# Causal attention scores on 64 rows of the array, even heads first and then odd, with three score banks

## What was changed

Score products read 64 rows only (0 to 63 for an even head, 64 to 127 for an odd one), of queries and of keys; the keys are held once, on all 128 rows. A query tile's slots go through all key blocks with the even heads, and then with the odd ones; the row-maximum items take the odd heads first. The transposed scores rotate over three PSUM banks instead of two (five instead of four for the last tile), which the accumulator of the values gives up, as it holds one parity at a time and is copied out once for each. The causal mask, which now has 64 rows to work with, is added by two products, one for each half of the masked block. The masks come as bf16 by DMA, without a cast. The last tile's output steps for the even heads stand half-way through its slots.

```diff
-S1_BUFS, S2_BUFS, P_BUFS = 3, 2, 12
+S1_BUFS, S2_BUFS, P_BUFS = 3, 3, 12
...
-    later = np.where(c[None, :] > c[:, None], np.float32(-1e30), np.float32(0))
-    masks = np.stack([np.eye(P, dtype=np.float32), later, later.T])
+    later = c[None, :] > c[:, None]
+    masks = np.zeros((P, MASK_COLS), np.uint16)
+    for h in (slice(0, STK), slice(STK, P)):
+        masks[h, STK:2 * STK] = np.eye(STK, dtype=bool) * BF16_ONE
+        masks[h, ROW_MASK] = later[0:STK] * BF16_LEAST
+        masks[h, COL_MASK] = later.T[STK:P] * BF16_LEAST
...
-        for j in range(0, PAIRS, n):
-            out += [(p, j, n, 0, kw, 0) for p in range(2)]
+        out += [(p, j, n, 0, kw, 0) for p in (1, 0) for j in range(0, PAIRS, n)]
     else:
         rest = kw - BANK
         n = BANK // rest
-        for j in range(0, PAIRS, n):
-            out += [(p, j + i, 1, 0, BANK, 0) for i in range(n) for p in range(2)]
-            out += [(p, j, n, BANK, rest, 1) for p in range(2)]
+        for p in (1, 0):
+            for j in range(0, PAIRS, n):
+                out += [(p, j + i, 1, 0, BANK, 0) for i in range(n)] + [(p, j, n, BANK, rest, 1)]
     return out
...
-    slots = [[t, kb, p, None, None, None] for t in range(NT) for kb in range(t + 1) for p in range(2)]
+    slots = [[t, kb, p, None, None, None] for t in range(NT) for p in range(2) for kb in range(t + 1)]
...
-        slots[(t + 1) * (t + 2) + 1][4][0].append((t, "copy"))
+        for q in range(2):
+            slots[start[t] + (q + 1) * (t + 1)][4][3].append((t, f"copy{q}"))
...
-            steps = (("turn0", 0, 4), ("norm0", 0, 4), ("turn1", 1, 4), ("norm1", 1, 4), ("turn2", 2, 4),
-                     ("high", 2, 4), ("low", 2, 4), ("project0", 3, 4), ("project1", 3, 4), ("project2", 3, 4),
-                     ("project3", 3, 4), ("stats", 3, 4), ("apply", 4, 0))
+            steps = (("turn0", halfway[t] - enter[t], 4), ("norm0", halfway[t] - enter[t], 4),
+                     ("turn1", 0, 4), ("norm1", 0, 4), ("turn2", 2, 0),
+                     ("high", 2, 0), ("low", 2, 0), ("project0", 3, 0), ("project1", 3, 0), ("project2", 3, 0),
+                     ("project3", 3, 0), ("stats", 3, 0), ("apply", 3, 4))
...
-        S2 = [psum[:, b, :] for b in range(4)]
-        PV, BG = psum[:, 5:7, :], psum[:, 4, :]
+        S2 = [psum[:, b, :] for b in (0, 1, 6)]
+        S2_LAST = [psum[:, b, :] for b in (6, 0, 1, 2, 3)]
+        PV, BG = psum[:, 5, :], psum[:, 4, :]
...
-                    for p in range(2):
-                        r = slice(STK * p, STK * (p + 1))
-                        act.activation(kt[r, p, cols(u)], TR[2][r, 0:P], ACT.Copy).then_inc(kt_ready, 1)
+                    act.activation(kt[:, cols(u)], TR[2][:, 0:P], ACT.Copy).then_inc(kt_ready, 1)
...
-                if step == "copy":
-                    act.wait_ge(pv_done, batch_base[t] + 2 * (t + 1))
+                if step in ("copy0", "copy1"):
+                    q = int(step == "copy1")
+                    act.wait_ge(pv_done, batch_base[t] + (q + 1) * (t + 1))
                     if t:
-                        act.wait_ge(bg_o, 2 * t)
-                    act.activation(o_sb[:], PV, ACT.Copy).then_inc(o_read, 1)
+                        act.wait_ge(bg_o, 2 * (t - 1) + q + 1)
+                    act.activation(o_sb[:, q], PV, ACT.Copy).then_inc(o_read, 1)
...
                 diagonal = k0 + kw == (t + 1) * P
+                r = slice(STK * q, STK * (q + 1))
                 for i in range(nh):
-                    ins = pe.matmul(dst[:, i * kw:(i + 1) * kw], qt[:, j + i, cols(t)], kt[:, q, k0:k0 + kw],
+                    ins = pe.matmul(dst[:, i * kw:(i + 1) * kw], qt[r, j + i, cols(t)], kt[r, k0:k0 + kw],
                                     start=(i == 0), stop=not diagonal, skip_group_check=True)
                 if diagonal:
-                    ins = pe.matmul(dst[:, 0:nh * kw].rearrange("p (h k) -> p h k", h=nh)[:, :, kw - P:kw],
-                                    masks[:, 0, :], masks[:, 1, :].unsqueeze(1).broadcast_to([P, nh, P]),
+                    block = dst[:, 0:nh * kw].rearrange("p (h k) -> p h k", h=nh)[:, :, kw - P:kw]
+                    m = masks[r, ROW_MASK]
+                    pe.matmul(block, masks[r, PICK[0]], m.unsqueeze(1).broadcast_to([STK, nh, P]),
+                              start=False, stop=False, skip_group_check=True)
+                    ins = pe.matmul(block[:, :, STK:P], masks[r, PICK[1]],
+                                    m[:, 0:STK].unsqueeze(1).broadcast_to([STK, nh, STK]),
                                     start=False, stop=True, skip_group_check=True)
                 ins.then_inc(s1_done, 1)
...
             def s2_piece(use, t, kb, p, g):
                 dst = s2_bank(use)
-                if use < last_use + 2:
+                if use < last_use + S2_BUFS:
                     if use >= S2_BUFS:
                         pe.wait_ge(p_ready, use - S2_BUFS + 1)
-                elif use < last_use + 4:
+                elif use < last_use + len(S2_LAST):
                     pe.wait_ge(s1_read, len(s1_order))
                 else:
-                    pe.wait_ge(p_ready, use - 4 + 1)
+                    pe.wait_ge(p_ready, use - len(S2_LAST) + 1)
                 diagonal = kb == t
-                ins = pe.matmul(dst, kt[:, p, cols(kb)], qt[:, 4 * g:4 * g + 4, cols(t)],
+                r = slice(STK * p, STK * (p + 1))
+                ins = pe.matmul(dst, kt[r, cols(kb)], qt[r, 4 * g:4 * g + 4, cols(t)],
                                 start=True, stop=not diagonal, skip_group_check=True)
                 if diagonal:
-                    ins = pe.matmul(dst, masks[:, 0, :], masks[:, 2, :].unsqueeze(1).broadcast_to([P, 4, P]),
+                    block = dst.rearrange("p (h k) -> p h k", h=4)
+                    m = masks[r, COL_MASK]
+                    pe.matmul(block[:, :, 0:STK], masks[r, PICK[0]],
+                              m[:, STK:P].unsqueeze(1).broadcast_to([STK, 4, STK]),
+                              start=False, stop=False, skip_group_check=True)
+                    ins = pe.matmul(block, masks[r, PICK[1]], m.unsqueeze(1).broadcast_to([STK, 4, P]),
                                     start=False, stop=True, skip_group_check=True)
                 ins.then_inc(s2_done, 1)
 
             def values(batch, t, kb, p):
                 pe.wait_ge(p_ready, 4 * batch + 4)
-                if kb == 0 and p == 0 and t:
-                    pe.wait_ge(o_read, t)
+                if kb == 0 and t + p:
+                    pe.wait_ge(o_read, 2 * t + p)
                 for g in range(4):
-                    ins = pe.matmul(PV[VW * g:VW * (g + 1), p, :], vals[:, kb, :],
+                    ins = pe.matmul(PV[VW * g:VW * (g + 1), :], vals[:, kb, :],
                                     probs[:, (4 * batch + g) % P_BUFS, :], start=(kb == 0), stop=(kb == t),
                                     skip_group_check=True)
                 ins.then_inc(pv_done, 1)
```

More of the change, by code:

```diff
@@ L23 @@
 U32 = mybir.dt.uint32
+U16 = mybir.dt.uint16
 ALU = mybir.AluOpType
@@ L65 @@
 PHASES = 4
+BF16_ONE, BF16_LEAST = np.uint16(0x3F80), np.uint16(0xF14A)
+PICK = slice(STK, STK + P), slice(0, P)
+ROW_MASK = slice(3 * STK, 5 * STK)
+COL_MASK = slice(5 * STK, 7 * STK)
+MASK_COLS = 7 * STK
 def split12(v):
@@ L89, in constants @@
     c = np.arange(P)
-    later = np.where(c[None, :] > c[:, None], np.float32(-1e30), np.float32(0))
-    masks = np.stack([np.eye(P, dtype=np.float32), later, later.T])
+    later = c[None, :] > c[:, None]
[4 more added lines that the diff above has]
+        masks[h, COL_MASK] = later.T[STK:P] * BF16_LEAST
     return {
         "c_ident": np.eye(P, dtype=np.float32),
-        "c_masks": masks.transpose(1, 0, 2),
+        "c_masks": masks,
         "c_qbias": q_bias,
@@ L182, in attention_slots @@
         at += 6
+    halfway = enter[:NT - 1] + [start[NT - 1] + NT + 1]
+    busy.add(halfway[NT - 1])
     turn3 = []
@@ L207, in attention_slots @@
     assert turn3[NT - 1] + 1 < scores + 2 * (NT - 1)
-    return (slots, [sum(at < e for at in turn3) for e in enter], [sum(e < at for e in enter) for at in turn3])
+    turned3_before = [[sum(at < e for at in turn3) for e in half] for half in (halfway, enter)]
+    projected_before = [sum(e < at for e in enter) for at in turn3]
+    normed_before = [2 * p + (projected_before[NT - 2] == NT - 1 and p == NT - 1 and halfway[NT - 1] < at)
+                     for p, at in zip(projected_before, turn3)]
+    return slots, turned3_before, projected_before, normed_before
 def build(nc, A, out):
@@ L231, in build @@
         ident = sb("ident", [P, P])
-        masks = sb("masks", [P, 3, P], BF16)
+        masks = sb("masks", [P, MASK_COLS], BF16)
         w0 = sb("w0", [P, NT, 2, PAIRS])
@@ L288, in build @@
         wq_raw = at("wq_raw", c_at, 110, [P, KC, H0 * D0])
-        mask_raw = at("mask_raw", c_at, 54, [P, 3, P])
         wf_hi = at("wf_hi", c_at, 0, [P, WBUFS, WCH], F32R)
```

(28 more changed lines are left out.)

## The program it belongs to

```python
x = x + _layernorm(attn0(_layernorm(x)))   # linear memory attention
x = x + _layernorm(ffn0(_layernorm(x)))    # gated, 512 -> 1792 -> 512
# third layer, on the normalised x of shape (1, 1024, 512):
qkv = hidden_states @ Wqkv
q = qkv[..., :nH * d].reshape(B, S, nH, d)      # nH = 32, d = 16
k = qkv[..., nH * d:nH * d + d]                 # one head of keys
v = qkv[..., nH * d + d:]                       # one head of values
scores = jnp.einsum('bqhd,bkd->bhqk', q, k) * scale
alibi = slopes[:, None, None] * (pos_k - pos_q)
scores = jnp.where(causal, scores + alibi, NEG_INF)
probs = jax.nn.softmax(scores, axis=-1)
attn = jnp.einsum('bhqk,bkd->bqhd', probs, v).reshape(B, S, H)
return attn @ Wo
# fourth layer: base matrix plus two of 28 low-rank experts
```

## The kernel as it stood

| | before |
|---|---|
| median of 3 runs | 848.21 us (845.97 to 849.87) |
| profiled execution, its own time | 849.18 us |
| span of the profile | 847.4 us |
| TensorE (PE) busy | 788.8 us, 93% |
| TensorE weight loads (PEld) | 541.6 us, 64% |
| VectorE (DVE) busy | 494.2 us, 58% |
| ScalarE (ACT) busy | 373.1 us, 44% |
| GpSimd (POOL) busy | 247.1 us, 29% |
| granted TensorE clock, mean | 0.984 |

### Profiler output for the unedited kernel

The page is one execution under the profiler, slowest core; times in us unless marked ns, Lnnn a source line. Parts: engine busy times, 40 slices in busy tenths (PEclk is TensorE's granted clock), DMA queues, the critical chain, the costliest instruction groups (busy, mean ns, idle before and its releaser), DMA issues.

```text
span 847.4 us, 10309 instructions
## 1 busy us (share of the span) xinstructions
PE 788.8 (93%) x3920; PEld 541.6 (64%) x3920; DVE 494.2 (58%) x913; ACT 373.1 (44%) x639; POOL 247.1 (29%) x216
## 2 busy tenths in 40 slices
PE   4999998899999899999899899999999999999984
PEld 3558887777787678777788555655545453345773
DVE  4455875445312455544476787787877777153654
ACT  3344556232333423321534345555555656785112
POOL 0114556554365664432500300022001003020124
PEclk9999999999999999999999899999999999999998
DMA  9712001422223222210000110001000000000011
GB/s 330 308 64 113 1 1 38 165 75 85 102 75 112 74 93 94 74 38 2 0 2 2 52 39 3 1 3 49 2 1 1 2 1 2 12 0 1 1 38 62
DMA packets 11697, 44.86 MB, mean 53 GB/s; under 512 B 1952, under 2 KB 2848, under 8 KB 10368
## 3 DMA queue, kind: packets, MB, share of 16 engines
q1 hardware_dynamic: 11648, 44.21, 14.7%
HBM read 41.84 MB, written 2.10 MB: 52 GB/s over the span
## 4 chain that ended last, share of the span: by engine, by line
PE 75%; DVE 11%; issue 4%; ACT 4%; POOL 3%; DMA 1%; SPq 1%; POOLq 0%; ACTq 0%; PEldq 0%; DVEq 0%
PE psum L1153 10%; PE psum L1155 9%; PE psum L1154 9%; PE psum L1393 9%; PE psum L1405 8%; PE psum L1293 8%; DVE hid_lo L576 6%; PE psum L1158 6%; PE psum L1213 3%; PE psum L1182 3%; PE psum L1184 3%; PE psum L1183 3%; PE psum L1296 2%; PE psum L1396 2%; DMA wo_raw<-in_wo 1%
## 5 line engine op out<-in xcount | busy, mean ns | idle before, releaser
L989 ACT ACTIVATE probs<-psum 128x512 f32<-128x512 f32 x288 | 164.6, 602 | 122.9 <-PE psum L1393 80.4
L679 DVE TENSOR_REDUCE rowmax<-psum 128x1 f32<-128x512 f32 (+3 forms) x304 | 186.5, 657 | 52.6 <-PE psum L1296 35.1
L1008 POOL TENSOR_TENSOR rstd<-ve,mhalf 128x1 f32<-128x1 f32 x64 | 37.3, 582 | 349.3 <-DVE ve L500 341.1
L1393 PE MATMUL psum<-qt,kt 128*128 128x512 f32 x288 | 127.9, 464 | 4.7 <-ACT probs L989 3.9
L576 DVE TENSOR_TENSOR hid_lo<-hid,hid_hi 128x512 fp32r<-128x512 f32 x28 | 75.3, 2690 | 94.4 <-ACT hid_hi L800 94.4
L1293 PE MATMUL psum<-kt,qt 128*128 128x512 f32 (+3 forms) x384 | 126.9, 389 | 0.3
L1043 POOL TENSOR_TENSOR wf_lo<-wf_raw,wf_hi 128x1536 fp32r<-128x1536 f32 x28 | 98.5, 3517 | 85.3 <-ACT wf_hi L800 85.2
L800 ACT ACTIVATE wf_hi<-wf_raw 128x1536 fp32r<-128x1536 f32 x28 | 41.6, 1486 | 132.8 <-PE psum L1155 127.2
L1393 PEld LDWEIGHTS psum<-qt,kt 128*128 128x128 f32 x288 | 53.9, 191 | 70.9 <-ACT probs L989 59.5
L1182 PE MATMUL psum<-mt_hi,wf_hi 128*128 128x512 f32 x224 | 87.7, 391 | 2.0 <-POOL wf_lo L1043 1.7
L1184 PE MATMUL psum<-mt_hi,wf_lo 128*128 128x512 f32 x224 | 87.2, 389 | 0.0
(11 more groups left out here) (154 smaller groups left out, 1323.7 us busy)
## 6 DMA issues: line engine op xcount, KB each, us to landing
wf_raw<-in_wf SPq DMA_DIRECT2D x28, 768.0 KB, 4.3
wo_raw<-in_wo SPq DMA_DIRECT2D x9, 1024.0 KB, 9.5
x<-in_x SPq DMA_DIRECT2D x8, 256.0 KB, 11.1
wq_raw<-in_wq SPq DMA_DIRECT2D x4, 512.0 KB, 7.4
out<-x SPq DMA_DIRECT2D x8, 256.0 KB, 2.0
we_raw<-in_we SPq DMA_DIRECT2D x4, 382.0 KB, 4.0
wkv_raw<-in_wkv SPq DMA_DIRECT2D x1, 1088.0 KB, 4.9
qbias<-in_c_qbias SPq DMA_DIRECT2D x1, 768.0 KB, 6.4
```

The costliest lines, as they stand in the source:

```text
L679: dve.tensor_reduce(rowmax[:, b, part, q, j:j + nh], s1_bank(use)[:, 0:nh * kw].rearrange("p (h k) -> p h k", h=nh), X, ALU.max)\
L989: act.activation(probs[:, use % P_BUFS, :], s2_bank(use), ACT.Exp).then_inc(p_ready, 1)
L1393: ins = pe.matmul(dst, kt[:, p, cols(kb)], qt[:, 4 * g:4 * g + 4, cols(t)], start=True, stop=not diagonal, skip_group_check=True)
```

## Forecast, written ahead of the run

TensorE was taken to set the attention stage's pace, VectorE becoming the limit next: -37 (pairs) + 18 + 5 (second masks) - 8 (third bank) - 3 (diagonal slots, copies) = -25 us, giving 823 us, range 803 to 846 us.

## Timing with the edit

Run time went up by 2.2%.

The changed kernel took 868.10 us as the median of 4 runs (861.91 to 873.12), the kernel before 849.04 us (845.97 to 850.01): 1.0223 times as long, 95% interval 1.0185 to 1.0261. It is slower by 19 us, where 25 us less was forecast. Its four runs were not equal: two at a mean granted clock of 0.982 and 0.984 took 864.13 and 861.91 us, two at 0.969 and 0.971 took 873.12 and 872.07 us. The profile is of the fastest, so its span (860.1 us) shows 12.7 us of the 19 us; the rest came with the clock.

The account below looks back on a forecast made before the run.

Parts of the forecast that it names:

- step 3: Granted clock over the whole kernel: the prediction had no term for a change of it.
- Step 1: Score products in the attention slots: neighbours on opposite halves cost one 0.22 us pitch, not two; ceiling 47 us, 37 taken.
- VectorE would become the limit: Attention slots: VectorE, 75% busy, leaves at most 58 us of 235 us, so 37 of the 47 us were taken.
- Step 2: Changes between 64-row and 128-row products on TensorE: the prediction had no term for them.
- Step 4: Second mask on diagonal pieces: half of 0.21 us each for about 180, 18 us back, plus about 5 us in projection.
- Step 5: Attention stage: third score bank saves 8 us of waits; diagonal slots, earlier even-head copy and single key copy some 3 us.
- The way to the other side: Halves do not run at once; masks add 23 us against 11 us from bank and copies: 860 us; chance of slower 0.11.

## Afterwards

### Why the prediction was wrong

The forecast was 823 us, 25 us less than before; the kernel took 868 us, 19 us more. It was wrong in sign and in size.

**The main cause.** The score products on 64 rows, and the second mask product that they need, made the kernel slower, and not the reordering around them. With the products and the masks put back on all 128 rows, and the new order, the third bank and the split copies kept, the kernel took 835.6 us against 848.6 us before and 868.1 us with the change. Of the 32.5 us between, the second mask product is 11.4 us (the full-row kernel with two masks took 847.0 us), and the 64 rows themselves are 21 us: they were to bring 37 us. About half of the 21 us is clock (an estimate, step 3); the rest is changes of height and dearer masks, larger than what the few pairs gave.

**Step 1: a neighbouring pair of score products runs at once; 212 pairs at 0.22 us make 47 us, of which the prediction took 37.** The mechanism is real: two products on opposite halves start together (both at 642.44 us in the trace, 3 ns apart). The prediction took it that even heads in one list always meet odd heads in the other, as the odd come first there. But the row maxima run some slots ahead of their tile, and only 93 of 321 neighbouring score products were on opposite halves. From one score product to the next it took 84.5 us in all with full rows and two masks and 76.3 us after; with the steps from a score product to a mask it is 13.6 us less, not 37. With every row-maximum product moved to the free half (its maxima then belong in part to the other head of the pair) the kernel took 847.4 us, 20.7 us less, which shows what the pairing lacked; with every one on the busy half it took 907 to 943 us. The prediction took 37 of its 47 us because VectorE would become the limit; that never came into play: even with the row-maximum products on the free half VectorE was busy for 41.8 of the 50 us from 600 us on.

**Step 2: nothing was priced for a change of height.** In the slots 62 score products follow a turn or a projection, which use all 128 rows. With full rows a score product started 0.028 us (median) after a turn and 0.231 us after a projection product, after the change 0.202 and 0.327 us; the sum, with the five transposes of shift values, went from 7.5 to 16.2 us, 0.14 us for each, and in the other direction from 14.7 to 19.5 us: 13.5 us together, as much as the pairs gave. Behind a value product, which also uses all rows but 32 columns, a score product starts 0.52 us later with either height, so nothing is added there. The last tile, where there are no row maxima to pair with, shows the cost without the gain: 47.5 us with full rows and two masks, 51.0 us after, both at full clock, and 2.3 of the 3.5 us are such returns from a full-height product (1.2 to 3.5 us). No run takes the changes of height away by themselves; their cost is read from the traces. The Trainium skill, page TensorEngine Tiling (Array Packing), Key Properties, says that a change of the tiling mode drains the engine; the 0.17 us more behind a turn and 0.10 us more behind a projection product agree with that. That it is a drain, and not a weight load that can't be pulled ahead, no run here tells apart.

**Step 3: the clock was taken as unchanged.** The changed kernel's runs had a mean granted clock of 0.969 to 0.984, the full-row kernel with two masks 0.985 to 0.992. A mean of 0.977 instead of 0.989 over 865 us is 21 us more at the half level, so about 10 us lost (an estimate, as if all of TensorE's work there took twice as long), half of the 21 us that the 64 rows cost; it is also the 10 us between the changed kernel's own runs (862 and 864 us against 872 and 873 us). In the profiled run the fall came from 492 to 502 us, and TensorE was busy without a gap before it and in it. That half-height products bring it is shown by the kernel with all of them on one half at a time: 153.6 us at half clock in one stretch, against 10.2 us at most in the changed kernel's profile, and 7 us at most with full rows. The Trainium skill, page TensorE: Matmul & The Clock Gate, Part 1, ties the gate to how busy TensorE has lately been; by the busy time of the profile (50.00 of 50 us at 0.50) that does not hold here, and the measurement decides. What exactly the chip counts stays open.

**Step 4: the second mask, 18 us in the slots and 5 us before them.** It was sized too high: 11.4 us with full rows, and 10.0 us when it is left out of the changed kernel. The 0.21 us for a mask, of which it took half for each of 180 diagonal pieces, was one row; over the slots of the kernel before, the next product started 0.04 us after a mask in the median. The pieces were more, 216 in all slots and 24 ahead of them, at 0.05 us each with full rows. On 64 rows the masks of the slots, first and second, cost 10.2 us more than on 128 (20.1 to 30.3 us from a mask to the next mask or score product), which the prediction had at nothing. Half of the time between two masks comes back as a longer wait of the next instruction.

**Step 5: third bank 8 us; diagonal slots, earlier copy and single copy of the keys 3 us.** The bank was right, with 7.3 us. The rest brought 5.7 us with the keys still copied twice, so the single copy is not in it; what of the order, the earlier copy, the masks by DMA and the last tile's fifth bank brought it, no run tells.

**The way to the other side** that the prediction named gave 860 us on the ground that the halves would not run at once. The sign came out so, but not the reason: they do, too seldom. That 860 is near 868 is luck: 23 us of it were masks that cost 11.4, and it had nothing for the height or the clock.

The sum with the measured terms: 848.6 us, less 13.0 (bank and order), plus 11.4 (second mask), is 847.0 us. In the profiled run the slots are then 13.8 us longer with 64 rows (300.7 to 314.5 us): 13.5 for changes of height, 10.2 for masks (20.1 to 30.3 us), 3.6 for the other steps, less 13.6 for what follows a score product (score or mask, 141.5 to 127.9 us). That makes 861 us, and the run took 861.9. These distances hold the half clock of that run: 10.2 us of its slots, so about 5 of the 13.8 us (an estimate). The other 6 us of the median are those of the runs with a lower clock.

### What to carry to other kernels

Before giving a product half of the array, count from the program's order how many of its neighbours will be on the other half, and how many are of another height: each pair of opposite halves brought up to 0.2 us, each return from a turn cost about as much and each from a projection product 0.1 us. Half-height products that come one after the other on the same half bring nothing (0.23 us from start to start in a full queue, as with full rows) and may take the clock down with them. When one change bundles several steps, price each on its own: the cheap ones here (a third score bank, a new order with earlier copies) were worth 13 us, and the one they were made for took back more.

### What was not expected of the hardware

TensorE was held at the 1.2 GHz level for 153.6 us, busy by the profile for 100.00 of the 100 us from 500 us on, when its score products were 64 rows high and always on one half; with 128 rows, and one mask or two, the longest stretch at that level was 7 us. Even with every row-maximum product on the free half the granted clock was lower (0.966 to 0.974) than with full rows (0.985 to 0.992), with half-clock stretches of 20.5 and 10.2 us near 480 and 505 us; so the full-row kernel with two masks, at 846.95 us, was not beaten by 847.36 us with these pairs. A bf16 mask product behind another took 0.067 us in the median on 64 rows and 0.039 us on 128.
